# Second edge pass: transposed one-hots built on ScalarE with an absolute difference and a relu, three quads ahead

**Trace summary.** One profiled execution on the slowest core, in us unless ns is written; L12 is line 12 of the kernel. 1 busy time (PEld: TensorE's weight loads), 2 busy tenths in 40 slices (PEclk: granted clock), 3 DMA queues, 4 the chain that ended last, 5 costly groups with the idle time before them and its releaser, 6 DMA issues. The chain is left out here.

```text
span 3217.7 us, 48588 instructions
## 1 busy us (share of the span) xinstructions
PE 2416.1 (75%) x11946; PEld 1874.0 (58%) x11946; DVE 2465.3 (77%) x5962; ACT 1142.9 (36%) x3885; POOL 1955.3 (61%) x1957
## 2 busy tenths in 40 slices
PE   4895888988888888896688847666776666666644
PEld 3664666666666666665333436555666666665533
DVE  7444898898988898888566647877777777777868
ACT  2442455555555555553255501111111111111206
POOL 1001777777777777774500057777777777777464
PEclk9797999999999999997799977989888888888865
DMA  5387766666666666663000133333333333333131
GB/s 112 62 228 209 204 194 194 193 196 196 191 191 192 195 193 196 193 193 111 21 19 25 32 91 82 82 81 81 75 77 79 82 81 82 82 81 81 35 61 41
DMA packets 253626, 387.12 MB, mean 120 GB/s; under 512 B 70853, under 2 KB 168881, under 8 KB 249642
## 3 DMA queue, kind: packets, MB, share of 16 engines
q0 software_dynamic: 86432, 239.62, 27.8%
q1 hardware_dynamic: 132662, 130.96, 16.2%
q10 hardware_dynamic: 34260, 13.43, 1.7%
HBM read 342.88 MB, written 40.92 MB: 119 GB/s over the span
## 5 line engine op out<-in xcount | busy, mean ns | idle before, releaser
L1829 POOL DMA_INDIRECT pair<-d_table,e_idx x884 | 886.0, 1002 | 569.0 <-ACT e_idx L1941 299.9
L1094 POOL DMA_INDIRECT pair<-d_table,e_idx x884 | 901.6, 1020 | 276.5 <-issue 252.4
L1993 PE MATMUL e_p_x<-pair,iden 128*128 128x264 f32 x884 | 340.8, 473 | 313.4 <-issue 211.2
L1960 ACT COPY pair<-e_p_r 122x264 f32<-122x264 f32 x442 | 167.3, 378 | 860.9 <-PE e_p_r L2019 837.7
L1308 PE MATMUL e_p_x<-big,e_oht 128*128 x1768 | 454.8, 380 | 0.0
L1308 PEld LDWEIGHTS e_p_x<-big,e_oht 128*128 128x128 f32 x1768 | 336.9, 191 | 46.2
L1993 PEld LDWEIGHTS e_p_x<-pair,iden 128*128 128x128 f32 x884 | 160.6, 226 | 343.3 <-issue 283.5
L1995 PEld LDWEIGHTS e_p_x<-big,e_oht 128*128 128x128 f32 x1768 | 327.5, 229 | 45.6
L1298 PE MATMUL e_p_t<-e_wbd,e_feat 128*128 128x512 f32 x442 | 243.6, 633 | 145.2 <-DVE pair L1146 117.4
L2019 PE MATMUL e_p_r<-pair,e_oh 128*122 128x132 f32 x1768 | 278.9, 307 | 77.9 <-DVE pair L1883 77.6
L1995 PE MATMUL e_p_x<-big,e_oht 128*128 x1768 | 325.3, 315 | 0.0
(11 more groups left out here) (359 smaller groups left out, 4012.9 us busy)
## 6 DMA issues: line engine op xcount, KB each, us to landing
pair<-d_table,e_idx POOLq DMA_INDIRECT x1768, 2.5
e_node<-d_node SPq DMA_DIRECT2D x28, 960.0 KB
e_node<-d_node SPq DMA_DIRECT2D x111, 240.0 KB
d_table<-tab_kmv SPq DMA_DIRECT2D x54, 360.0 KB
e_feat<-in_edge_attr ACTq DMA_DIRECT2D x442, 16.0 KB
e_feat<-in_edge_attr SPq DMA_DIRECT2D x442, 16.0 KB
e_gate<-d_gate SPq DMA_DIRECT2D x84, 64.5 KB
d_decay<-pair SPq DMA_DIRECT2D x7, 512.0 KB, 4.0
```

Source lines behind the costliest of these rows:

```text
L1094: nc.gpsimd.indirect_dma_start(rows[:, c % RQ0 * QS + t, 0:3 * D], None, k.d_table0, bass.IndirectOffsetOnAxis(ap=idx[c // LQ0 % 3][:, c % ...
L1829: nc.gpsimd.indirect_dma_start(rows[:, r, :], None, k.d_table1, bass.IndirectOffsetOnAxis(ap=idx[c // LQ % 2][:, c % LQ * QS + t:c % LQ * ...
L1993: M(x[:, 2 * h:2 * h + 2, 0:W], k.iden[:, :], rows[:, r + 2 * h:r + 2 * h + 2, :], start=True, stop=False)
```

**Timings so far.**

| | us |
|---|---|
| median of three runs | 3219.7 |
| lowest and highest run | 3217.8 and 3222.8 |
| the profiled execution, first to last instruction | 3217.7 |

**Task.**

```python
def _L1_gnn_ref(node_embeddings, edge_index, edge_type, ...):
    x_src = (node_embeddings @ W_src + b_src).reshape(num_nodes, H, D)
    x_dst = (node_embeddings @ W_dst + b_dst).reshape(num_nodes, H, D)
    e = edge_emb[edge_type].reshape(-1, H, D)
    combined = jax.nn.leaky_relu(x_src[src] + x_dst[dst] + e, negative_slope=0.2)
    logits = jnp.einsum('ehd,hd->eh', combined, att)
    mx = jax.ops.segment_max(logits, dst, num_segments=num_nodes)
    ex = jnp.exp(logits - mx[dst])
    sums = jax.ops.segment_sum(ex, dst, num_segments=num_nodes)
    msg = x_src[src] * (ex / sums[dst])[..., None]
    agg = jax.ops.segment_sum(msg, dst, num_segments=num_nodes)
    ...
```

**Modification.** The transposed one-hot moves from DVE to ACT. There it takes two instructions: abs(node - partition number), then relu(1 - that), in place in `oht`. The first is called `distance`, the second keeps the name `transposed_onehot`. DVE makes two small operands at the start (`unpart`, the negative partition numbers, and `ones`), which ACT uses as biases. ACT builds for quad c+3 in `emit(c)`: the difference at the very start, the relu after the copy of the first half of w (or at the end, while no w is live). Before, DVE built for c+2.

```diff
+        unpart, ones = sb("unpart", [P, 1]), sb("ones", [P, 1])
+        signs, distanced = sem("signs"), sem("distanced")
             def _(dve):
+                V.tensor_scalar(unpart[:, :], k.part[:, :], -1.0, None, ALU.mult).then_inc(signs, 1)
+                V.memset(ones[:, :], 1.0).then_inc(signs, 1)
                 ...
-                def transposed_onehot(i, c):
-                    u = c // LQ % 2
-                    if c % LQ == 0:
-                        dve.wait_ge(node_in[u], ...)
-                    if i is not None or c >= 4:
-                        dve.wait_ge(x_summed, nth(i, c - 3))
-                    q = c % LQ * QS * P
-                    V.tensor_scalar(oht[c % 4][:, :], node[u][:, q:q + QS * P], k.part[:, :], None, ALU.is_equal).then_inc(oht_built, 1)
                 def emit(i, c):
-                    if live(i, c + 2):
-                        transposed_onehot(i, c + 2)
                 ...
-                for c in range(2):
-                    transposed_onehot(None, c)
             def _(act):
+                def distance(i, c):
+                    u = c // LQ % 2
+                    if c % LQ == 0:
+                        act.wait_ge(node_in[u], ...)
+                    if i is not None or c >= 4:
+                        act.wait_ge(x_summed, nth(i, c - 3))
+                    q = c % LQ * QS * P
+                    A.activation(oht[c % 4][:, :], node[u][:, q:q + QS * P], ACT.Abs, bias=unpart[:, :]).then_inc(distanced, 1)
+
+                def transposed_onehot(i, c):
+                    act.wait_ge(distanced, nth(i, c + 1))
+                    A.activation(oht[c % 4][:, :], oht[c % 4][:, :], ACT.Relu, bias=ones[:, :], scale=-1.0).then_inc(oht_built, 1)
+
                 def emit(i, c):
+                    if live(i, c + 3):
+                        distance(i, c + 3)
                     ...
                             A.copy(bound[w // 4 % 2][0:R_LAST + 1, t:t + 2, :], p_r[h][0:R_LAST + 1, :, 0:W]).then_inc(evicted, 1)
+                            if h == 0 and live(i, c + 3):
+                                transposed_onehot(i, c + 3)
                     ...
+                    if live(i, c + 3) and not live(i, w):
+                        transposed_onehot(i, c + 3)
                 ...
                 index(None, 0)
+                act.wait_ge(signs, 2)
+                for c in range(3):
+                    distance(None, c)
+                    transposed_onehot(None, c)
```

More of the change, by code:

```diff
@@ L1845, in _ @@
                 pre = v.n
-                def transposed_onehot(i, c):
-                    u = c // LQ % 2
-                    if c % LQ == 0:
-                        dve.wait_ge(node_in[u], 32 * (c // LQ // 2 + 1) if i is None else i * 32 + 32 * (c // LQ // 2 + 1))
-                    if i is not None or c >= 4:
-                        dve.wait_ge(x_summed, nth(i, c - 3))
-                    q = c % LQ * QS * P
-                    V.tensor_scalar(oht[c % 4][:, :], node[u][:, q:q + QS * P], k.part[:, :], None, ALU.is_equal).then_inc(oht_built, 1)
                 counted = {}
@@ L1941, in index @@
                     A.copy(idx[u][:, :], index1[:, bass.ds(nth(i, c, QS), LQ * QS)]).then_inc(idx_in, 1)
+                def distance(i, c):
+                    u = c // LQ % 2
+                    if c % LQ == 0:
+                        act.wait_ge(node_in[u], 32 * (c // LQ // 2 + 1) if i is None else i * 32 + 32 * (c // LQ // 2 + 1))
+                    if i is not None or c >= 4:
[5 more added lines that the diff above has]
+                    A.activation(oht[c % 4][:, :], oht[c % 4][:, :], ACT.Relu, bias=ones[:, :], scale=-1.0).then_inc(oht_built, 1)
                 def emit(i, c):
                     w, m = c - LAG, c - LQ
+                    if live(i, c + 3):
+                        distance(i, c + 3)
                     if c % LQ == 2 and live(i, c - 2 + LQ):
```

**Outcome.** The edit saved 0.56% of the run time.

The changed kernel's median is 3207.1 us (ten runs, 3199.1 to 3214.6) against 3221.3 us of the kernel before in ten runs beside it. The ratio is 0.9944, 95% interval 0.9930 to 0.9958, so some 18 us less (14 to 23 by the interval); the two medians are 14.2 us apart. The forecast was 3209.3 us, with 10.4 us less than before. The direction and the time were right; the gain was larger than the sum gave.

A forecast was written before the change was run, and what follows sets the result against it. POOL's back-to-back gathers were taken as the bound, though 77% busy. Terms of -7.4 and -3 us, the others 0, made -10.4 us: a span of 3207.3 us, plus 2.0 us to the median, 3209.3 us; range 3195 to 3224 us.

The forecast's parts named there:

- Step 2: Second edge pass: without line 1854 on DVE, its direct hold on POOL's gathers goes, 7.4 us, one for one.
- Step 3: Remaining DVE instructions meet gathers in another phase, with shorter rounds and more waiting: 3 us less (17 less to 50 more).
- Rival C: Port-pair rule: line 1854 is the root of all the gathers' excess; 43 us go, 3177 us; chance 0.05.
- Rival A: No measurable difference: line 1854's neighbours on DVE hold the gathers instead; saving 0 to 6 us, 3213 to 3220; chance 0.29.
- Step 4: ACT gains two 128 x 512 instructions a quad, 0.68 us each (bounds 0.60 and 0.70), hidden: worth 0.
- Steps 5 to 7: SP's group loads waiting on `oht_built`, the pass's start (0.3 us later against 0.4 earlier), its unchanged end: together worth 0.
- the 4 us between 54 and 50: Gather stretch beyond 884 pitches is 54 us: 50 us from lengthened gathers, the rest a few hundredths of rounding each.
- the lowest rate, 0.023 us a gather: Step 3's lower bound: all gathers at the excess of rounds with waits at both ends, 17 us less.

**Why the prediction was right, and where its size was off.**

The reading of the bound held. POOL's gathers set the pass, DVE's freed 0.5 us a quad is worth nothing as time (it reappears as 108 us more of waiting), and only the lengthening of gathers by DVE's instructions is to be had. The run with the equally long sum is the proof: same load as before, excess of the changed kernel.

Step 2, the direct hold of line 1854, was put at 7.4 us, one for one. It is 7.3 us before and 7.3 us again where it is the only long holder left. There, taking it away shortened the stretch by 6.2 us, near to one for one.

Step 3 is the term that was mis-sized: 3 us for what the other instructions would hold less, and it was 9.9 us (5.8 beside line 1883, 4.8 beside 1896, nothing beside 1872, less 0.7 of the rest). The mechanism given for it was wrong as well. I derived it from the length of DVE's round and from more rounds that wait. The number of rounds that begin without a wait did fall much as I guessed (from 156 to 111 of 208). But the run with the sum has 144 of them, near to the old kernel's, and the lower excess all the same: 0.038 us a gather in rounds with no wait at either end, against 0.050 without line 1854's own in the kernel before. So it is the hold of line 1854 that raises the excess at its neighbours, and not the length of the round. What it changes there is where the gathers fall, and so much of step 3 stands: they meet the instructions in another phase. Beside the adds, 28 gathers take 1.13 us or more before and none in the changed kernel, 40 with the comparison put back and one with the sum in its place. By which steps the hold brings this about isn't shown. That a held gather simply meets the next instruction and is held there too doesn't fit the trace before: the gather behind one that line 1854 held by more than 0.08 us (36 of them) has 0.01 us of excess, the one behind a gather that it let through (77) 0.14 us, and the first three behind have 0.16 and 0.19 us together. By its own sign (excess beside 1872 and 1883 far from 25 us) step 3 missed as well: it is 19.0 us.

Rival C took line 1854 for the root of the others' excess too; that is true for 10 of the 35.6 us, not for all. Its reason was the inference of the Trainium skill (SBUF — State Buffer, on which operations grab the shared pair) that tensor_tensor doesn't hold up DMA. For these gathers it doesn't hold: beside the scaling they take 1.47 us with both operands in SBUF and 0.95 us with one in PSUM. The prediction told only this half of the page's rule. The same list says that a VectorE instruction with two SBUF inputs contends with a GpSimd instruction that reads SBUF (the gather's row has e_idx among what it reads, the tile of its offsets), and that one with at most one SBUF input outside the two-port modes doesn't contend. Both sentences agree with the two measurements, so it isn't the whole page that the trace contradicts.

Rival A (the neighbours take over what line 1854 leaves) was the one most in earnest, and it didn't come. It is a real mechanism all the same: between the plain one-hot and the scaling, 15 us went over from one to the other. Between these two it is the next gather that pays, as the run with one operand in PSUM shows. Why the same doesn't happen when line 1854 goes isn't settled.

Step 4: two ACT instructions at 0.727 and 0.724 us where I had taken 0.68 with bounds of 0.60 and 0.70; just above the bound, without consequence, since even a third one costs nothing. No table is loaded for them. Steps 5 to 7 held: PE's first quad starts 14.2 us after the first gather and started 14.4 us after it before, and the next stage starts 39 us after the last gather, as in the earlier trace rows.

Three small slips of the working changed nothing: the 4 us between 54 and 50 are thousandths of a microsecond a gather, and not hundredths; the lowest rate, 0.023 us a gather, gives 15 us less and not 17 (35.6 - 884 x 0.023); and the longest gather beside line 1867 is 0.04 us over the median, not 0.03.

The forecast for the time was 2 us off, for the gain 8 us by the ratio and 4 us by the two medians. The first is partly luck: the median of the kernel before lay between 3221 and 3231 us in the four sets of runs, and it was 3219.7 in the three runs that the forecast started from.

**What to carry to other kernels.**

When GpSimd issues gathers back to back, it is the bound though its busy share reads 77%: add the fixed 0.30 us before each. Then look at what VectorE runs when a gather starts, for an instruction that holds it up costs there directly and can also change what its neighbours cost. That part can go either way: taking away line 1854 freed 7.3 us beside it and 9.9 us elsewhere, freeing the plain one-hot alone gave nothing, and with the other two freed line 1854 cost its own 7 us and no more. So measure such an effect on the whole pass, not beside the instruction. The cure need not be another engine: one of two operands in PSUM, for two instructions, took 34 us of excess away with all the work left on VectorE.

**What the hardware showed that I had not expected.**

A tensor_tensor of 0.66 to 0.68 us with both operands in SBUF holds a gather that starts with it for about 0.5 us (1.45 and 1.47 us instead of 0.94); with one operand in PSUM it isn't held (0.95 us). A reduction of 0.50 us doesn't hold it either, a comparison of bf16 numbers of 0.48 us does (1.21 us). The second of two memsets of 6.0 us stretches the fourth gather, which started shortly before it, to 7.5 to 8.4 us in seven of nine traces, though gathers that start while the first memset runs take their 0.94 to 1.04 us; cut into pieces of 0.72 us the memsets stretch one gather to 1.55 us in one of three traces, and none in the other two. And a hold can be passed on unchanged: the excess of 25.7 us stayed 25.7 us when the instruction beside which 14.9 of them stood had stopped holding anything.
